# Attention scores over five PSUM banks, with merged turns and inverses on ScalarE, in a fused transformer block

## The chip, the cores and the metric

The kernel runs on all 8 cores of one Trainium2 chip; each core computes one of 8 sequences, with no traffic between cores. The metric is the device time of the slowest core in microseconds (us), the median over runs.

## What is computed

Per core, x is 512 rows of 128 values. A spectral layer, a windowed attention with a gated feed-forward part, and the spectral layer again:

```python
def spectral(x, theta, phi):           # noise terms added to theta and phi
    n = layernorm(x)
    return sqrt((n @ cos(theta))**2 + (n @ sin(phi))**2)

x = x + 0.5 * spectral(x)
y = layernorm(x)
h = y + attention(layernorm(y) * g1 + b1)        # the residual starts from the normed y
x = x + h + ffn(layernorm(h) * g2 + b2)          # silu(n @ w1) * (n @ w3) @ w2, 352 hidden
x = x + 0.5 * spectral(x)

# attention: 16 heads of 8 values, rotary positions,
mask = (j <= i) & (i - j <= 128)
probs = softmax(where(mask, q @ k.T / sqrt(8), -big))
```

## The kernel before

The four tiles of 128 rows come in three units (first, second, and third with fourth). Each engine has one queue of its own, written out by hand as a list of calls at the end of its block (GpSimd L310 to 330, ScalarE L484 to 612, VectorE L768 to 866, TensorE L1062 to 1187), and semaphores join the queues. An engine works strictly in the order of its list, so a call whose semaphore isn't there yet holds all behind it. There is no planner in the code: the order is the list.

**Attention.** Queries are cut in 16 blocks of 32 rows, each with a window of at most 160 keys. A score matrix has 128 partitions (4 heads of a quad x 32 queries) and there are 4 quads of heads. Blocks are worked in 5 groups (`GROUPS`, L42: four blocks, then four times three), a quad of a group in one PSUM bank of 512 columns: `SCORE_BANK` is S0 to S3 for quads 0 to 3 (L142). For each group and quad the steps are

- `mask` (L941): TensorE writes -1e30 and zeros at the corners; it must wait until the exponential of the bank's last user is done (L951);
- `score` (L959): 4 products per block, in all four banks, quad by quad inside a block;
- `maximum` (L699): VectorE reduces each block of the bank, negated, to `nmax`, or to `nmax_offset` for the pairs in `OFFSET` (L55);
- `shift` (L982): TensorE adds the negated maximum to the bank. For pairs in `OFFSET` there is none: ScalarE takes the maximum as the bias of one exponential per block (`exp_blocks`, L417) in place of one for the bank (`exp`, L409);
- `turn` (L706): VectorE transposes the probabilities in 32x32 blocks into `prob_T`;
- `weigh` (L992): TensorE multiplies by the values of a whole tile of 128 queries, with a column of ones that sums the probabilities. A tile needs the turns of the last group that holds one of its blocks (`LAST_GROUP`, L46).

The first group's blocks have 32, 64, 96 and 128 keys, each laid out in 128 columns (512 in all).

**After it.** `normalise` (L715) takes the reciprocal of the sums and multiplies, on VectorE. Then, tile by tile: transpose and output product (`attn_T`, `project_out`), `residual`, statistics, `norm2`, `hidden` and `hidden_gate` (w1, w3), the sigmoid made of three activations of ScalarE, `gate`, `project_down`, `sum_x2`, and the second spectral layer (`turned_x2`, `spectral_2`, `square_2`, logarithm and exponential for the root), `x3_`, and a DMA per tile. All square roots, inverses and sigmoids are made with logarithms and exponentials of one table; sines need another one, so ScalarE loads a table once more (L487), behind `sines` and `centred_x`.

**Banks.** `CHAIN_BANK` (L153) holds a tile's weighing and all that follows; `GATE_BANK` (L154) the gate products. `keep_warm` (L872) issues matmuls of 512 columns whose result nobody reads.

## Time and profile before

| | us |
|---|---|
| median of 3 runs | 66.20 |
| lowest, highest | 66.03, 66.22 |
| the profiled execution | 66.22 |
| its span, core 5 (first to last instruction) | 64.4 |
| what lies around the span | 1.8 |
| busy: TensorE, VectorE, ScalarE, GpSimd | 53.3, 48.8, 47.4, 17.6 |

A span runs from the first to the last instruction of a core. Matmuls overlap one another, so TensorE's busy time counts more than it occupies. The durations in the rows include fill and drain that a following instruction of the same engine can overlap; where many stand in a row, the distance from start to start tells what one costs.

### The profile page before, as it was taken

The numbers are of one execution on the slowest core, as the hardware profiler recorded it, in microseconds if no ns is written. First come the engines' busy times: TensorE is split into PE (matmuls) and PEld (weight loads), VectorE is DVE, ScalarE is ACT, GpSimd is POOL, SyncE is SP. The second block draws the span as 40 slices with busy tenths as digits, with TensorE's granted clock in tenths as the row PEclk, the third lists the DMA queues.
The fourth block names the chain that finished last, engine by engine and source line by source line (L and its number), as shares of the span: only waits on it lengthen the run. The fifth ranks groups of instructions, "written<-read, shape, count | busy, mean of one in ns | idle before, by whom it ended". The sixth has DMA issues, their size and how long they took to land.

```text
span 64.4 us, 2463 instructions; the slowest of 8 cores (63.8 to 64.4 us)
## 1 busy us (share of the span) xinstructions
PE 53.3 (83%) x1023; PEld 37.5 (58%) x1023; DVE 48.8 (76%) x132; ACT 47.4 (74%) x141; POOL 17.6 (27%) x38
## 2 busy tenths in 40 slices
PE   0899948697999999999889898939999999799400
PEld 0335625273874865757357785839689799645100
DVE  1239029599899899995999999988997965985640
ACT  2513997989458999680998688683929889997940
POOL 5700162400368059300022600220600078002000
PEclk9999999999999999999999999999999999999998
DMA  0477597100000000000000000000000000000121
GB/s 0 141 192 147 116 313 313 64 0 0 15 5 0 0 0 10 0 10 0 0 0 0 10 0 0 10 0 10 0 10 0 0 10 0 0 0 0 44 76 44
DMA packets 1722, 2.48 MB, mean 39 GB/s; under 512 B 176, under 2 KB 1200, under 8 KB 1712
## 3 DMA queue, kind: packets, MB, share of 16 engines
q1 hardware_dynamic: 1568, 2.07, 11.5%
q10 hardware_dynamic: 144, 0.26, 1.1%
q8 instruction: 8, 0.13, 0.8%
q14 instruction: 2, 0.02, 0.1%
HBM read 2.07 MB, written 0.26 MB: 36 GB/s over the span
## 4 chain that ended last, share of the span: by engine, by line
PE 48%; DVE 19%; ACT 17%; issue 6%; DMA 5%; DVEq 0%
PE ps L1010 9%; PE ps L977 8%; DMA raw<-angles 5%; PE ps L988 5%; PE ps L1050 5%; PE ps L924 5%; DVE nmax L703 5%; ACT mag L335 4%; DVE nmax_offset L703 3%; PE ps L1031 3%; DVE prob_T L713 3%; PE ps L1044 2%; PE ps L937 2%; ACT sq L335 2%; PE ps L956 2%
## 5 line engine op out<-in xcount | busy, mean ns | idle before, releaser
L713 DVE STREAM_TRANSPOSE prob_T<-prob 128x480 f32<-128x480 f32 (+1 forms) x20 | 12.5, 659 | 0.1
L874 PE MATMUL ps<-ident_b 128*128 128x512 bf16 x29 | 10.7, 446 | 1.9 <-POOL ident_b L243 1.9
L335 ACT ACTIVATE prob<-ps 128x480 f32<-128x480 f32 (+1 forms) x14 | 8.1, 580 | 2.3 <-PE ps L988 2.1
L703 DVE TENSOR_REDUCE nmax<-ps 128x3 fp32r<-128x480 f32 (+1 forms) x14 | 8.8, 654 | 0.4 <-PE ps L977 0.3
L1010 PE MATMUL ps<-v_heads,prob_T 128*32 128x36 f32 x560 | 7.4, 202 | 1.0 <-issue 1.0
L1010 PEld LDWEIGHTS ps<-v_heads,prob_T 128*32 128x32 f32 x560 | 6.3, 110 | 3.0 <-issue 1.9
L988 PE MATMUL ps<-nmax,ident_r 128*128 128x480 f32 (+1 forms) x14 | 6.5, 464 | 0.7 <-DVE nmax L703 0.5
L335 ACT ACTIVATE prob<-ps,nmax_offset 128x160 f32<-128x160 f32 x18 | 5.8, 396 | 1.5 <-DVE nmax_offset L703 1.5
L335 ACT ACTIVATE ln_var<-mv,const_col 128x1 f32<-128x1 f32 (+1 forms) x17 | 4.7, 290 | 2.5 <-DVE mv L628 2.4
L977 PE MATMUL ps<-rope,q_heads 32*128 32x160 f32 (+4 forms) x128 | 5.6, 304 | 0.5 <-ACT q_heads L335 0.5
L874 PEld LDWEIGHTS ps<-ident_b 128*128 128x128 bf16 x29 | 3.1, 112 | 4.2 <-POOL ident_b L243 1.9
L977 PEld LDWEIGHTS ps<-rope,q_heads 32*128 32x128 f32 x128 | 4.4, 185 | 1.6 <-DVE rope L692 0.6
L924 PE MATMUL ps<-n1T,qkv_sb 128*128 128x128 f32 (+1 forms) x24 | 4.6, 324 | 0.3 <-ACT n1T L335 0.3
L703 DVE TENSOR_REDUCE nmax_offset<-ps 128x3 f32<-128x480 f32 x6 | 3.9, 644 | 0.7 <-PE ps L977 0.6
L335 ACT ACTIVATE q_heads<-rope,qkv_sb 128x128 f32<-128x128 f32 (+1 forms) x11 | 4.3, 444 | 0.0
L924 PEld LDWEIGHTS ps<-n1T,qkv_sb 128*128 128x128 f32 x24 | 3.5, 190 | 1.4 <-ACT n1T L335 1.0
L304 POOL TENSOR_TENSOR gated<-weighted,sig 128x384 f32<-128x384 f32 x2 | 2.0, 996 | 8.2 <-ACT sig L335 5.1
L988 PEld LDWEIGHTS ps<-nmax,ident_r 128*128 128x128 f32 x14 | 2.7, 193 | 2.2 <-DVE nmax L703 1.6
L1050 PE MATMUL ps<-late_sb,gated 128*128 128x128 f32 x24 | 3.6, 288 | 0.4 <-DVE gated L750 0.3
L1050 PEld LDWEIGHTS ps<-late_sb,gated 128*128 128x128 f32 x24 | 3.0, 193 | 1.1 <-DVE gated L750 1.0
L956 PE MATMUL ps<-corner,ident_b 128*128 128x192 bf16 x16 | 3.3, 251 | 0.4 <-ACT prob L335 0.2
L335 ACT ACTIVATE v_heads<-ps,qkv_sb 128x256 f32<-128x256 f32 x8 | 3.6, 501 | 0.0
(99 smaller groups left out, 112.9 us busy)
## 6 DMA issues: line engine op xcount, KB each, us to landing
late_sb<-late SPq DMA_DIRECT2D x1, 640.0 KB, 6.9
cos_sin<-tables SPq DMA_DIRECT2D x1, 512.0 KB, 5.7
qkv_sb<-qkv SPq DMA_DIRECT2D x1, 358.0 KB, 3.8
raw<-angles ACTq DMA_DIRECT2D x1, 256.0 KB, 3.5
out<-x SPq DMA_DIRECT2D x4, 64.0 KB, 1.6
xt<-x SPq DMA_DIRECT2D x2, 64.0 KB, 3.1
xt<-x SPq DMA_DIRECT2D x1, 128.0 KB, 3.7
```

Source lines behind the costliest of these rows:

```text
L304: g.tensor_tensor(gated[:, t], weighted[:, t], sig[:, t], ALU.mult).then_inc(gated_pool, 1)
L335: return nc.scalar.activation(*a, **k)
L703: v.tensor_reduce((nmax_offset if (g, i) in OFFSET else nmax)[:, g, i, 0:n], SCORE_BANK[i][:, 0:n * cs].rearrange("p (j c) -> p j c", c=cs ...
L713: v.transpose(dst, src).then_inc(turned, 1)
L874: mm(bank.rearrange("p (b n) -> p b n", b=4), ident_b[:, :], ident_b[:].unsqueeze(1).to_broadcast([P, 4, P]), start=True, stop=True)
L924: ins = mm(PROJ_BANK[k][i][:, at + m * n:at + (m + 1) * n], weights, n1T[:, cols(k)], start=True, stop=True)
L956: mm(corners(bank, n), ident_b[:, :], corner[:].unsqueeze(1).to_broadcast([P, n, 2, BQ]), start=True, stop=True, skip_group_check=True)
L977: ins = mm(SCORE_BANK[i][:, (m + 1) * cs - keys:(m + 1) * cs], q_heads[part, j].rearrange("p c n -> p (c n)"), rope[part, 1, low:low + key ...
L988: mm(SCORE_BANK[i][:, 0:n * cs].rearrange("p (j c) -> p j c", c=cs), ident_r[:, :], nmax[:, g, i, 0:n].unsqueeze(2).to_broadcast([P, n, cs ...
L1010: ins = mm(CHAIN_BANK[t][part, VC * i:VC * (i + 1)], prob_T[:, i, at:at + BQ], v_heads[:, key, i, :], start=(key == max(j - TJ, 0)), stop= ...
L1031: ins = mm(CHAIN_BANK[t][:, c * P:(c + 1) * P], w1[:, c * P:(c + 1) * P], n2T[:, tile_cols(t)], start=True, stop=True)
L1050: ins = mm(CHAIN_BANK[t][:, 0:P], gated[:, t, c * P:(c + 1) * P], w2[:, c * P:(c + 1) * P], start=(c == 0), stop=(c == CHUNKS - 1))
```

## The change

It does the following.

- **Five banks in turn.** Group g, quad i uses bank (4g + i) mod 5 of S0 to S3 and OUT_BANK (`score_bank`). The bank's last user is the quad five before, so the masks of group g wait for the last exponential of group g-2 and the first three of g-1. Tile 0's chain bank goes to X, the last one's to S1, and the gate banks move.
- **384 columns in group 0**: the four blocks end at columns 64, 128, 256 and 384 (`FIRST_ENDS`); maximum and shift are done in two parts (`even_parts`).
- **Turns of two quads**: `turn2` transposes two quads in one instruction, for seven of the ten pairs: both of groups 1 to 3, and the first of group 4.
- **Inverses on ScalarE** for tiles 0 to 2: `den_ln` and `den_exp` in place of the reciprocal.
- **OFFSET** has five pairs of groups 3 and 4 in place of six of groups 2 to 4.
- `centred_x` copies on VectorE, no longer on ScalarE.
- 17 fill matmuls go and 4 are new, and all four lists are in another order.

The diff of the functions (blank lines left out):

```diff
@@ -43,6 +43,9 @@
 NG = len(GROUPS)
+FIRST_ENDS = (64, 128, 256, 384)
+
+
 LAST_GROUP = tuple(max(g for g, blocks in enumerate(GROUPS) if blocks[0] < TJ * (t + 1)) for t in range(TILES))
@@ -52,7 +55,10 @@
 NORM1_POOL = 2
-OFFSET = ((2, 0), (2, 2), (3, 0), (3, 2), (4, 0), (4, 2))
+ACT_SUMS = 3
+
+
+OFFSET = ((3, 0), (3, 2), (4, 0), (4, 2), (4, 3))
 def handed_back(g, i):
...
@@ -139,7 +145,11 @@
         ps = ctx.enter_context(nc.psum_tensor("ps", [P, 8, 512], FP32))
         S0, S1, S2, S3, OUT_BANK, TURN_BANK, X, Y = (ps[:, i, :] for i in range(8))
-        SCORE_BANK = (S0, S1, S2, S3)
+        RING = (S0, S1, S2, S3, OUT_BANK)
+
+        def score_bank(g, i):
+
+            return RING[(QUADS * g + i) % len(RING)]
         XT_BANK = (X, OUT_BANK, TURN_BANK)
@@ -150,8 +160,8 @@
         PROJ_BANK = ((OUT_BANK, Y), (Y, Y), (Y, TURN_BANK))
         V_BANK = (X, Y)
-        CHAIN_BANK = (OUT_BANK, TURN_BANK, Y, S0)
-        GATE_BANK = (X, X, S1, S3)
+        CHAIN_BANK = (X, TURN_BANK, Y, S1)
+        GATE_BANK = (S0, S0, S2, S3)
         x_in = tuple(sem(f"x_in_{k}") for k in range(len(UNITS)))
...
@@ -209,7 +219,13 @@
         def layout(g):
-            return GROUPS[g], (P if g == 0 else WIN)
+            return GROUPS[g], (FIRST_ENDS if g == 0 else tuple(WIN * (m + 1) for m in range(len(GROUPS[g]))))
+
+        def even_parts(g):
+
+            if g == 0:
+                return (0, 2, FIRST_ENDS[0], 0), (2, 2, P, FIRST_ENDS[1])
+            return (0, len(GROUPS[g]), WIN, 0),
         def corners(bank, n):
...
@@ -410,22 +426,29 @@
                 act.wait_ge(shifted, handed_back(g, i))
                 if g > 0:
                     act.wait_ge(turned, QUADS * (g - 1) + i + 1)
-                blocks, cs = layout(g)
-                n = len(blocks) * cs
-                activation(prob[:, i, 0:n], SCORE_BANK[i][:, 0:n], ACT.Exp).then_inc(exp_done, 1)
+                n = layout(g)[1][-1]
+                activation(prob[:, i, 0:n], score_bank(g, i)[:, 0:n], ACT.Exp).then_inc(exp_done, 1)
             def exp_blocks(g, i):
                 act.wait_ge(max_done, QUADS * g + i + 1)
                 act.wait_ge(turned, QUADS * (g - 1) + i + 1)
-                blocks, cs = layout(g)
-                for m in range(len(blocks)):
-                    part = slice(m * cs, (m + 1) * cs)
-                    ins = activation(prob[:, i, part], SCORE_BANK[i][:, part], ACT.Exp, bias=nmax_offset[:, g, i, m:m + 1])
+                for m in range(len(GROUPS[g])):
+                    part = slice(m * WIN, (m + 1) * WIN)
+                    ins = activation(prob[:, i, part], score_bank(g, i)[:, part], ACT.Exp, bias=nmax_offset[:, g, i, m:m + 1])
                 ins.then_inc(exp_done, 1)
             def centred_weights():
                 act.wait_ge(spec_c_mm, 1)
                 activation(spec_c[:], MEAN_BANK[:, 0:2 * P], ACT.Copy).then_inc(spec_c_ready, 1)
+
+            def den_ln(t):
+                act.wait_ge(weighed, QUADS * (t + 1))
+                oT = CHAIN_BANK[t][:, 0:HEADS * (HD + 1)].rearrange("p (h e) -> p h e", h=HEADS)
+                activation(rden[:, t], oT[:, :, HD], ACT.Ln).then_inc(den_lns, 1)
+
+            def den_exp(t):
+                act.wait_ge(den_lns, t + 1)
+                activation(rden[:, t], rden[:, t], ACT.Exp, scale=-1.0).then_inc(den_act, 1)
             def attn_T(t):
                 act.wait_ge(attnT_mm, t + 1)
...
                 dve.wait_ge(scores, QUADS * g + i + 1)
-                blocks, cs = layout(g)
-                n = len(blocks)
-                v.tensor_reduce((nmax_offset if (g, i) in OFFSET else nmax)[:, g, i, 0:n], SCORE_BANK[i][:, 0:n * cs].rearrange(
-                    "p (j c) -> p j c", c=cs), AX, ALU.max, negate=True).then_inc(max_done, 1)
+                for m, n, cs, at in even_parts(g):
+                    src = score_bank(g, i)[:, at:at + n * cs].rearrange("p (j c) -> p j c", c=cs)
+                    ins = v.tensor_reduce((nmax_offset if (g, i) in OFFSET else nmax)[:, g, i, m:m + n], src, AX, ALU.max, negate=True)
+                ins.then_inc(max_done, 1)
             def turn(g, i):
-                blocks, cs = layout(g)
-                n = len(blocks)
                 dve.wait_ge(exp_done, QUADS * g + i + 1)
-                j0 = blocks[0]
-                dst = prob_T[:, i, j0 * WIN:(j0 + n) * WIN].rearrange("p (j c) -> p j c", c=WIN)[:, :, WIN - cs:WIN]
-                src = prob[:, i, 0:n * cs].rearrange("p (j c) -> p j c", c=cs)
-                v.transpose(dst, src).then_inc(turned, 1)
+                n = layout(g)[1][-1]
+                at = GROUPS[g][0] * WIN
+                v.transpose(prob_T[:, i, at:at + n], prob[:, i, 0:n]).then_inc(turned, 1)
+
+            def turn2(g, i):
+
+                dve.wait_ge(exp_done, QUADS * g + i + 2)
+                n = layout(g)[1][-1]
+                at = GROUPS[g][0] * WIN
+                v.transpose(prob_T[:, i:i + 2, at:at + n], prob[:, i:i + 2, 0:n]).then_inc(turned, 2)
             def normalise(t):
                 dve.wait_ge(weighed, QUADS * (t + 1))
                 oT = CHAIN_BANK[t][:, 0:HEADS * (HD + 1)].rearrange("p (h e) -> p h e", h=HEADS)
-                v.reciprocal(rden[:, t], oT[:, :, HD]).then_inc(den_done, 1)
-                dve.wait_ge(den_done, t + 1)
+                if t < ACT_SUMS:
+                    dve.wait_ge(den_act, t + 1)
+                else:
+                    v.reciprocal(rden[:, t], oT[:, :, HD]).then_inc(den_dve, 1)
+                    dve.wait_ge(den_dve, t + 1 - ACT_SUMS)
                 dst = attn[:, t].rearrange("p (h d) -> p h d", h=HEADS)
                 v.tensor_tensor(dst, oT[:, :, 0:HD], rden[:, t].unsqueeze(2).to_broadcast([P, HEADS, HD]),
                                 ALU.mult).then_inc(attn_done, 1)
...
@@ -940,26 +973,27 @@
             def mask(g, i):
-                blocks, cs = layout(g)
-                n = len(blocks)
+                bank = score_bank(g, i)
+                user = QUADS * g + i - len(RING)
                 if g == 0 and i == 0:
                     pe.wait_ge(first_made, 1)
                     pe.wait_ge(spec_c_ready, 1)
                 if g == 0 and i > 0:
                     pe.wait_ge(sq_out[0], i)
-                if g > 0:
-                    pe.wait_ge(exp_done, QUADS * (g - 1) + i + 1)
-                bank = SCORE_BANK[i]
-                if cs == P:
-                    mm(bank[:, 0:n * P], ident_b[:, :], first_mask[:].rearrange("p j c -> p (j c)"), start=True, stop=True)
+                if user == -1:
+                    pe.wait_ge(rot_out[0], 1)
+                if user >= 0:
+                    pe.wait_ge(exp_done, user + 1)
+                if g == 0:
+                    mm(bank[:, 0:FIRST_ENDS[-1]], ident_b[:, :], first_mask[:, :], start=True, stop=True)
                 else:
+                    n = len(GROUPS[g])
                     mm(corners(bank, n), ident_b[:, :], corner[:].unsqueeze(1).to_broadcast([P, n, 2, BQ]),
                        start=True, stop=True, skip_group_check=True)
             def score(g):
-                blocks, cs = layout(g)
-                n = len(blocks)
+                blocks, ends = layout(g)
                 if g == 0:
                     pe.wait_ge(roped_dve[1], 1)
                     pe.wait_ge(heads_dve, 1)
@@ -974,20 +1008,20 @@
                     keys = BQ * (j + 1) - low
                     for i in range(QUADS):
                         part = slice(BQ * i, BQ * (i + 1))
-                        ins = mm(SCORE_BANK[i][:, (m + 1) * cs - keys:(m + 1) * cs], q_heads[part, j].rearrange("p c n -> p (c n)"),
+                        ins = mm(score_bank(g, i)[:, ends[m] - keys:ends[m]], q_heads[part, j].rearrange("p c n -> p (c n)"),
                                  rope[part, 1, low:low + keys], start=False, stop=True, skip_group_check=True)
-                        if m == n - 1:
+                        if j == blocks[-1]:
                             ins.then_inc(scores, 1)
             def shift(g, i):
-                blocks, cs = layout(g)
-                n = len(blocks)
                 if g == 0:
                     pe.wait_ge(ident_r_made, 1)
                 pe.wait_ge(max_done, QUADS * g + i + 1)
-                mm(SCORE_BANK[i][:, 0:n * cs].rearrange("p (j c) -> p j c", c=cs), ident_r[:, :],
-                   nmax[:, g, i, 0:n].unsqueeze(2).to_broadcast([P, n, cs]), start=False, stop=True,
-                   skip_group_check=True).then_inc(shifted, 1)
+                for m, n, cs, at in even_parts(g):
+                    dst = score_bank(g, i)[:, at:at + n * cs].rearrange("p (j c) -> p j c", c=cs)
+                    ins = mm(dst, ident_r[:, :], nmax[:, g, i, m:m + n].unsqueeze(2).to_broadcast([P, n, cs]), start=False, stop=True,
+                             skip_group_check=True)
+                ins.then_inc(shifted, 1)
             def weigh(t, i):
...
@@ -1032,14 +1065,9 @@
                 ins.then_inc(up_mm, 1)
             def hidden_gate(t):
+                pe.wait_ge(exp_done, (QUADS * (NG - 1), QUADS * (NG - 1), QUADS * (NG - 1) + 2, QUADS * (NG - 1) + 3)[t])
                 if t == 1:
                     pe.wait_ge(weighted_ready, 1)
-                if t == 0:
-                    pe.wait_ge(vbd_ready, 4)
-                if t == 2:
-                    pe.wait_ge(exp_done, QUADS * (NG - 1) + 2)
-                if t == 3:
-                    pe.wait_ge(exp_done, QUADS * NG)
                 for c in range(CHUNKS):
                     ins = mm(GATE_BANK[t][:, c * P:(c + 1) * P], w3[:, c * P:(c + 1) * P], n2T[:, tile_cols(t)], start=True, stop=True)
```

`first_mask` is laid out anew to match. The new lists, GpSimd's:

```
power(1) power(2) ones_columns() norm1(2) rope_both() rope_one(0) rope_one(1) residual_input(0) residual_input(1)
norm2(0) residual_sum(0) residual_sum(1) norm2(1) residual_input(2) residual_sum(2) residual_input(3) gate(0)
residual_sum(3) gate(1) power_2(0) power_2(1)
```

ScalarE:

```
turned_x(0) sines() turned_x(1) act.preload_act_table_set(...) square() x_ln(0) x_exp(0) mag_ln(0) centred_weights()
mag_exp(0) x_ln(1) turned_x(2) x_exp(1) square(1) x_ln(2) yn_ln(0) yn_exp(0) mag_ln(1) mag_exp(1) square(2) normedT(0)
yn_ln(1) yn_exp(1) y_ln(0) mag_ln(2) x_exp(2) mag_exp(2) normedT(1) split_heads(0,0) split_heads(0,1) split_heads(0,2)
yn_ln(2) yn_exp(2) spread_values(0,0) spread_values(0,1) exp(0,0) exp(0,1) normedT(2) exp(0,2) split_heads(1,0)
split_heads(1,1) split_heads(1,2) split_heads(1,3) exp(0,3) spread_values(0,2) spread_values(0,3) split_heads(2,0)
split_heads(2,1) split_heads(2,2) exp(1,0) exp(1,1) split_heads(2,3) exp(1,2) exp(1,3) y_exp(0) den_ln(0) exp(2,0)
den_exp(0) exp(2,1) exp(2,2) exp(2,3) spread_values(1,0) spread_values(1,1) spread_values(1,2) y_ln(1) attn_T(0)
exp_blocks(3,0) exp(3,1) exp_blocks(3,2) den_ln(1) y_exp(1) den_exp(1) exp(3,3) h_ln(0) h_exp(0) spread_values(1,3)
y_ln(2) attn_T(1) exp_blocks(4,0) normed2T(0) den_ln(2) h_ln(1) exp(4,1) den_exp(2) h_exp(1) exp_blocks(4,2)
exp_blocks(4,3) y_exp(2) attn_T(2) normed2T(1) sigmoid_exp(0) sigmoid_ln(0) sigmoid_out(0) h_ln(2) attn_T(3) h_exp(2)
sigmoid_exp(1) normed2T(2) h_ln(3) h_exp(3) sigmoid_ln(1) sigmoid_out(1) normed2T(3) sigmoid_exp(2) turned_x2(0)
sigmoid_ln(2) x2_ln(0) sigmoid_out(2) sigmoid_exp(3) x2_exp(0) sigmoid_ln(3) turned_x2(1) sigmoid_out(3) square_2(0)
x2_ln(1) mag2_ln(0) square_2(1) mag2_exp(0) x2_exp(1) x2_ln(2) turned_x2(2) mag2_ln(1) turned_x2(3) mag2_exp(1)
x2_exp(2) square_2(2) x2_ln(3) square_2(3) mag2_ln(2) x2_exp(3) mag2_exp(2) mag2_ln(3)
```

VectorE:

```
angle_weights() centred_x() x_stats_(0) x_stats_(1) power() x_stats_(2) x1_(0) x1_stats_(0) norm1(0) x1_(1)
x1_stats_(1) norm1(1) rotate(0,0) rotate(0,1) rope_first(0) x1_(2) last_heads(3) rope_first(1) x1_stats_(2)
rotate_both() maximum(0,0) maximum(0,1) maximum(0,2) turn(0,0) turn(0,1) maximum(0,3) turn(0,2) rotate(2,0) turn(0,3)
maximum(1,0) maximum(1,1) maximum(1,2) maximum(1,3) rotate(2,1) turn2(1,0) turn2(1,2) maximum(2,0) maximum(2,1)
maximum(2,2) maximum(2,3) normalise(0) turn2(2,0) turn2(2,2) maximum(3,0) maximum(3,1) maximum(3,2) residual(0)
maximum(3,3) h_stats_(0) turn2(3,0) normalise(1) turn2(3,2) maximum(4,0) residual(1) maximum(4,1) h_stats_(1)
maximum(4,2) maximum(4,3) turn2(4,0) normalise(2) turn(4,2) turn(4,3) clamp_up(0) residual(2) weight_up(0)
normalise(3) h_stats_(2) clamp_up(1) norm2(2) residual(3) h_stats_(3) weight_up(1) sum_x2(0) norm2(3) clamp_up(2)
x2_stats_(0) weight_up(2) clamp_up(3) sum_x2(1) gate(2) weight_up(3) x2_stats_(1) gate(3) sum_x2(2) x2_stats_(2)
sum_x2(3) x3_(0) x2_stats_(3) x3_(1) power_2(2) power_2(3) x3_(2) x3_(3)
```

TensorE (from the matmuls ahead of the second and third tile's spectral layer on; ahead of them `centred_x` comes behind `turned_x(1)` and a fill matmul, where it came ahead of both):

```
keep_warm(1,S3) spectral(1) spectral(2) mask(0,0) mask(0,1) normedT(0) project(0,0) project(0,1) normedT(1) mask(0,2)
mask(0,3) mask(1,0) project(1,0) project(1,1) score(0) values(0) values(1) shift(0,0) shift(0,1) normedT(2) shift(0,2)
mask(1,1) mask(1,2) project(2,0) mask(1,3) shift(0,3) score(1) project(2,1) shift(1,0) shift(1,1) weigh(0,0)
shift(1,2) weigh(0,1) mask(2,0) weigh(0,2) shift(1,3) mask(2,1) weigh(0,3) mask(2,2) mask(2,3) mask(3,0) score(2)
keep_warm(2,TURN_BANK) values(2) shift(2,0) keep_warm(1,TURN_BANK) shift(2,1) mask(3,1) shift(2,2) shift(2,3)
mask(3,2) mask(3,3) score(3) attn_T(0) keep_warm(1,TURN_BANK) weigh(1,0) mask(4,0) project_out(0) weigh(1,1)
shift(3,1) weigh(1,2) mask(4,1) mask(4,2) weigh(1,3) shift(3,3) mask(4,3) score(4) attn_T(1) weigh(2,0) project_out(1)
weigh(2,1) weigh(2,2) normed2T(0) weigh(2,3) shift(4,1) hidden(0) hidden_gate(0) normed2T(1) weigh(3,0) attn_T(2)
weigh(3,1) project_out(2) weigh(3,2) weigh(3,3) hidden(1) attn_T(3) hidden_gate(1) project_out(3) normed2T(2)
project_down(0) hidden(2) turned_x2(0) normed2T(3) hidden_gate(2) hidden(3) project_down(1) hidden_gate(3)
turned_x2(1) spectral_2(0) project_down(2) spectral_2(1) project_down(3) turned_x2(2) turned_x2(3) spectral_2(2)
spectral_2(3)
```

## Rows read from the trace of the kernel before

**Rows 1.** Cores: the slowest of the eight

```profile
core 5: 64.4 us, clock 0.997
```

**Rows 2.** The page: busy time (share of the span), and two of the slices

```profile
PE 53.3 (83%) x1023; PEld 37.5 (58%) x1023; DVE 48.8 (76%) x132; ACT 47.4 (74%) x141; POOL 17.6 (27%) x38
...
DVE  1239029599899899995999999988997965985640
...
PEclk9999999999999999999999999999999999999998
```

**Rows 3.** Groups by form: turns and exponentials; busy us, mean ns of one

```profile
L713 DVE STREAM_TRANSPOSE prob_T<-prob 128x480 f32<-128x480 f32 x16 | 9.9, 653 | 0.1
...
L335 ACT ACTIVATE prob<-ps,nmax_offset 128x160 f32<-128x160 f32 x18 | 5.8, 396 | 1.5 <-DVE nmax_offset L703 1.5
...
L335 ACT ACTIVATE prob<-ps 128x480 f32<-128x480 f32 x10 | 5.7, 573 | 1.0 <-PE ps L988 0.9
...
L713 DVE STREAM_TRANSPOSE prob_T<-prob 128x512 f32<-128x512 f32 x4 | 2.6, 686 | 0.0
```

**Rows 4.** Timeline of VectorE: start, us until the last ends, instruction, idle before

```profile
24.01 2.35 DVE L703 TENSOR_REDUCE nmax<-ps 128x3 fp32r<-128x480 f32 x4
...
28.84 0.22 DVE L718 RECIPROCAL rden<-ps 128x16 f32<-128x16 f32 x1
...
30.02 0.66 DVE L703 TENSOR_REDUCE nmax_offset<-ps 128x3 f32<-128x480 f32 x1 [0.64 <-PE ps L977]
...
33.46 1.76 DVE L713 STREAM_TRANSPOSE prob_T<-prob 128x480 f32<-128x480 f32 x3
...
38.75 0.54 DVE L740 TENSOR_SCALAR up<-ps 128x384 f32<-128x384 f32 x1
...
39.22 0.28 DVE L727 TENSOR_TENSOR h<-ps,y 128x128 f32<-128x128 f32 x1
...
43.73 0.26 DVE L718 RECIPROCAL rden<-ps 128x16 f32<-128x16 f32 x1 [0.47 <-PE ps L1010]
...
44.82 0.52 DVE L745 TENSOR_TENSOR weighted<-ps,up 128x384 f32<-128x384 f32 x1
...
47.79 0.25 DVE L624 BATCH_NORM_STATS2 st<-h 128x6 f32<-128x128 f32 x1
...
62.02 0.35 DVE L658 SCALAR_TENSOR_TENSOR x<-mag,rstd,x 128x128 f32<-128x128 f32 x1 [0.37 <-ACT mag L335]
```

**Rows 5.** Timeline of TensorE: scores, projection and fill matmuls (L874)

```profile
1.91 2.32 PE L874 MATMUL ps<-ident_b 128*128 128x512 bf16 x5 [1.91 <-POOL ident_b L243]
...
15.64 1.17 PE L977 MATMUL ps<-rope,q_heads 32*128 32x32 f32 x32 [0.45 <-ACT q_heads L335]
...
21.91 1.06 PE L924 MATMUL ps<-n1T,qkv_sb 128*128 128x256 f32 x4
...
22.90 1.10 PE L977 MATMUL ps<-rope,q_heads 32*128 32x160 f32 x24
...
28.08 0.59 PE L874 MATMUL ps<-ident_b 128*128 128x512 bf16 x2
...
28.90 1.10 PE L977 MATMUL ps<-rope,q_heads 32*128 32x160 f32 x24
...
40.20 1.10 PE L977 MATMUL ps<-rope,q_heads 32*128 32x160 f32 x24
```

**Rows 6.** Timeline of ScalarE: start, tail and what waits there

```profile
7.69 0.28 ACT L335 ACTIVATE xT<-ps 128x128 f32<-128x128 f32 x1
...
14.82 0.68 ACT L335 ACTIVATE q_heads<-rope,qkv_sb 128x128 f32<-128x128 f32 x2
...
46.47 0.57 ACT L335 ACTIVATE prob<-ps 128x480 f32<-128x480 f32 x1
...
48.29 0.30 ACT L335 ACTIVATE ln_var<-mv,const_col 128x1 f32<-128x1 f32 x1 [1.26 <-DVE mv L628]
...
61.61 0.31 ACT L335 ACTIVATE mag<-mag 128x128 f32<-128x128 f32 x1
```

348 lines of the change are left out of this document (171 added, 177 removed).

## The prediction

> **What bounds the kernel now.** I read the cores first: the slowest, core 5, takes 64.4 us at a granted clock of 0.997 [rows 1], so no core is held back and one trace stands for all. Its execution took 66.22 us, 1.8 us more than the span, and the median of the runs shown is 66.20 us; the sum below is made against 64.4 and 66.2.
>
> Then the slices: VectorE shows 8 or 9 tenths in nearly all slices from the tenth to the thirtieth, while no engine is at work for much over 83% of the span as a whole [rows 2]. The time therefore has three parts with different limits. Up to the first scores (15.64 us [rows 5]) a chain through the norm runs over all engines. From the first maxima to the last turn (47.79 us, where the statistics of the third tile follow it [rows 4]) VectorE is nearly without a pause: maxima, turns of the probabilities, normalisations. After that 14.6 us of latency chain follow, to the last x3, which starts at 62.02 and takes 0.35 [rows 4]; ScalarE carries most of it.
>
> The reader is to see in the groups by form that one turn of 128x480 takes 653 ns and one of 128x512 takes 686 ns [rows 3]: 33 ns for 32 more columns, so about 1.03 ns a column, and 480 columns are 0.50 us of streaming. Three of them in a row, from 33.46 on, take 1.76 us, 0.59 each [rows 4]. So 0.09 us of a turn is neither streaming nor hidden by its neighbour.
>
> **First scores: -0.25 us.** The copy of xc leaves ScalarE for VectorE (where it lies beside the table load), and the copy of the second transposed tile goes ahead of the table load; it stood behind it at 7.69 and held the first square until 7.86 [rows 6]. That is 0.17 to 0.28 us. Two more logarithms are put off behind the first magnitude. The second tile's norm gets early by more than 1 us by my count, but the scores wait for the three splits of the first tile's queries, of which the last two start at 14.82 [rows 6], and these follow the first rotation, which moves little. I take the 0.25 of the head of the chain: scores at 15.4. Bounds: 0, if rotation and splits give it back, and 0.8.
>
> **Second scores and first maxima of group 1: -1.9 us.** Between the first two score blocks lie 7.26 us (15.64 to 22.90 [rows 5]). Three things leave that stretch. The last projection of the keys, from 21.91 to the scores at 22.90 [rows 5], is issued behind the scores instead of ahead of them: 1.0 us. With the fifth bank the fourth mask of group 1 waits for the third exponential of group 0, no longer for the fourth. And group 0 has 384 columns instead of 512: each maximum (two reductions, of 128 and 256 columns) goes from about 0.62 to 0.5 us, each turn from 0.62 to 0.49, so 0.9 us on VectorE for four of each. No trace shows a reduction split in two; bounds are 0.39 us (384 columns streamed once) and 0.66 (one more fixed part of 0.15, all of it exposed), and I take 0.50, since the neighbour hides most of such a part in these rows. Against this, the values of both first tiles and two spreads on ScalarE now stand ahead of the first exponential and cost it some 0.4. Walking the four queues forward with start-to-start times I get the second scores at about 21.05 and the first maximum of group 1 at 22.1 instead of 24.01 [rows 4]. The rotation of the last keys (0.6 us of VectorE) moves behind these maxima and is added below.
>
> **Groups 1 to 4 on VectorE: -2.0 us, and 1.1 us of other work moved out.** Before, the stretch from 24.01 to 47.79 is 23.8 us [rows 4]. Out of it go
> - clamp, residual and weighting of tiles 0 and 2 (0.47 by the starts 38.75 and 39.22, 0.2, and 0.45 [rows 4]), 1.1 us, which come again in the tail;
> - three reciprocals on VectorE, each with its wait for itself: from 28.84 to 29.09, so 0.25 to 0.29 us each [rows 4], 0.8 us. ScalarE makes them as a logarithm and an exponential (0.35 us for both). Their cover is that ScalarE idled 1.26 us before the logarithm at 48.29 and otherwise has an exponential to make; without cover they would cost 1.0 us there;
> - the bubbles of seven pairs of turns merged into one instruction each, 7 x 0.09 = 0.63 us. The form with two blocks is not in the trace: bounds are 0 (each half pays for itself) and, the other way, a wait for the second exponential of a pair, see the rivals;
> - waits for the scores, 0.64 us at 30.02, and for the weighing, 0.47 at 43.73 [rows 4], 1.1 us. With five banks the scores of the next group start after the third exponential of this one (except where the order puts a mask of the group after next ahead of them), so they are there before VectorE asks. By my walk they are ready 0.2, 0.6 and 1.1 us ahead for groups 2, 3 and 4.
>
> With the rotation added this is 23.8 - 1.1 - 0.8 - 0.63 - 1.1 + 0.6 = 20.8 us, and the last turn ends at 22.1 + 20.8 = 42.9, 4.9 us ahead of the 47.79 of before.
>
> The trace gives 0.09 us for the merge of two turns [rows 3, 4]. The Trainium skill ("VectorE: DVE Perf Modes", section on the TRN2 errata) puts the measured fixed term of an instruction at about 150 cycles, 0.16 us, and says that it is exposed between instructions. By that, seven merges would bring 1.1 us and the sum would be 0.5 us lower; the durations (653 ns for 0.50 us of streaming [rows 3]) agree with the term, the start-to-start time does not, and I go by the latter.
>
> **Masks, shifts, fill matmuls: 0.** TensorE loses 17 fill matmuls and gets 4 new ones; group 0 has two shifts per quad instead of one; group 2 gets two more shifts (its maxima are no offsets now) and group 4 loses one. ScalarE has two triples of biased exponentials less in group 2 and one more in group 4, 0.4 us each. All lie beside VectorE as long as its maxima come first. POOL builds a smaller mask early, where it had waited, and its ones columns move behind two magnitudes; its residual inputs for tiles 2 and 3 now wait for a late inverse, and are due only at the residual of tile 2. No DMA is issued otherwise than before.
>
> **Tail: 0.3 us longer than before, from the last turn on.** Before, ScalarE goes from the end of its last exponential (46.47 + 0.57 = 47.04) to the end of its last instruction (61.61 + 0.31 = 61.92), 14.9 us [rows 6]. The new tail holds 2.2 us of ScalarE work more: the three parts of tile 0's sigmoid (1.5 us), two copies of tiles 1 and 2, an inverse. Of the waits in it (1.26 us at 48.29 alone [rows 6]) I count 1.7 us as filled by that work. So 15.4 us, from a last exponential at about 42.0, 57.4, then x3 of the last tile to 57.8 instead of 62.37. The copies, squares and logarithms at the very end are a chain with no cover, and their new order (square of the third tile behind the fourth copy) moves 0.2 us either way.
>
> **Sum.** 62.37 - 57.8 = 4.6 us. From this I take 0.6 back: in the walk six of the pair turns start within 0.35 us of the exponential that they wait for, and each later link puts VectorE back. So -4.0 us: span 60.4, time 66.2 - 4.0 = **62.2 us**.
>
> **The rivals.**
> - *TensorE and ScalarE become the pace* (0.22). TensorE is busy 83% of the span now and ScalarE 74% [rows 2]; in a span of 60 us they are nearer to full, and both work in order. Then the early scores are given back, and what stays is VectorE's own work, 0.9 + 0.8 + 0.6 us, less a little: 66.2 - 2.0 = 64.2.
> - *The tail closes up* (0.08): ScalarE goes without a wait after its last exponential, 1.6 us better: 60.6. Against it speaks that it waited even at the old start.
> - *Pair turns starve VectorE* (0.06), on the other side. A turn of two quads waits for both exponentials. ScalarE's second one ends 0.46 us later if whole, and 0.85 if made of three blocks of 396 ns, which overlap [rows 3]. Seven pairs, each exposed by a mean of 0.7 us, are +4.9 us: 67.1. From 0.6 us a pair the kernel is slower than before. For it speaks how closely my walk has them; against it, that before each pair but one VectorE has maxima of its own to do.
> - *The clock falls* (0.03). The granted clock stands at 9 tenths or more in every slice but the last [rows 2]. Five fill matmuls at the start, where it worked from idle, took 2.32 us, 0.46 each; later two of them took 0.59, with 0.21 from start to start [rows 5]. The first is the level of 1.2 GHz, the second that of 2.4. If work that now takes TensorE 6 us were done at the lower one, it would by these rows take 13: 69. Against it: the work that stays is squeezed together, and the fills that go stood between dense stretches. The Trainium skill ("TensorE: Matmul & The Clock Gate", section on the HAM clock gate) says that the throttled state is the default and only activity releases it, so fewer fills are a risk; no row here shows it after the start.
> - *Nothing comes of it* (0.03): the gain of the middle is lost in a tail of fixed latency, 66.2.
>
> **Chances.** The forecast has 0.58. Faster is the sum of the forecast, the first and the second rival, 0.88; a difference of under 0.3% (0.2 us, about what a measurement of this kernel can tell) 0.03; slower 0.09. The range from 60.9 to 64.8 holds the forecast, the first rival and part of the uncertainty of the split reductions and the merges (0.9 us together); it leaves out most of the closing tail and the slower cases.
>
> **What would show it.** Right: scores of group 1 near 21 us (22.90 before), of group 2 near 26 (28.90), of group 4 near 35 (40.20 [rows 5]), last turn ended near 43, no wait of VectorE above 0.3 us between; 960-column turns of about 1.15 us each; last exponential near 42; clock at full. Wrong: waits of VectorE for an exponential ahead of the pair turns; ScalarE waiting at the logarithm of the sums; TensorE waiting at a mask; turns of two over 1.3 us; or a tail longer than 16 us from the last exponential.

## The result and the profile after

The changed kernel takes 66.73 us in the median of its runs (66.06 to 67.19) against 66.18 of the kernel before on the same chip; the ratio is 1.0066 (95% interval 1.0042 to 1.009). It is slower by 0.7%, and the forecast was 62.2.

Three cores of the profiled execution (66.82 us) with their granted clocks (the next slowest is core 1), and then from the page the span, the busy times and the slices:

```profile
core 1: 64.6 us, clock 0.983
core 2: 63.9 us, clock 1.000
core 3: 65.0 us, clock 0.957
```

```profile
span 65.0 us, 2455 instructions; the slowest of 8 cores (63.9 to 65.0 us)
PE 53.3 (82%) x1015; PEld 39.0 (60%) x1015; DVE 47.4 (73%) x127; ACT 46.2 (71%) x144; POOL 17.7 (27%) x38
PE   0896959489998999998799989199999999997300
DVE  1249275589889899699899989805968896896540
ACT  2514999896399997406977985229696799969940
PEclk9999999999999999999999999955999999999985
```

TensorE is nearly idle in the 26th slice and VectorE in the 27th, ScalarE in both, and TensorE's clock stands at half, 1.2 GHz, in the 27th and 28th. VectorE on core 3 shows what became of the plan:

```profile
22.42 2.35 DVE L735 TENSOR_REDUCE nmax<-ps 128x3 fp32r<-128x480 f32 x4
27.00 1.18 DVE L749 STREAM_TRANSPOSE prob_T<-prob 128x960 f32<-128x960 f32 x1 [0.54 <-ACT prob L355]
31.14 2.24 DVE L749 STREAM_TRANSPOSE prob_T<-prob 128x960 f32<-128x960 f32 x2 [0.17 <-ACT prob L355]
38.91 0.62 DVE L735 TENSOR_REDUCE nmax_offset<-ps 128x3 f32<-128x480 f32 x1
44.58 1.18 DVE L749 STREAM_TRANSPOSE prob_T<-prob 128x960 f32<-128x960 f32 x1 [2.53 <-ACT prob L355]
45.86 1.23 DVE L742 STREAM_TRANSPOSE prob_T<-prob 128x480 f32<-128x480 f32 x2
```

The first maximum of group 1 starts 1.6 us earlier than before (24.01 [rows 4]), that of group 4 still 2.6 us. Before, on core 5, the latter stood at

```profile
41.51 0.62 DVE L703 TENSOR_REDUCE nmax_offset<-ps 128x3 f32<-128x480 f32 x1
```

Then VectorE waits 2.53 us for an exponential, and that exponential waits for TensorE. TensorE on core 3:

```profile
14.64 1.16 PE L957 MATMUL ps<-n1T,qkv_sb 128*128 128x128 f32 x8 [0.30 <-ACT n1T L355]
15.73 1.17 PE L1011 MATMUL ps<-rope,q_heads 32*128 32x32 f32 x32
21.30 1.10 PE L1011 MATMUL ps<-rope,q_heads 32*128 32x160 f32 x24
27.14 1.10 PE L1011 MATMUL ps<-rope,q_heads 32*128 32x160 f32 x24
31.86 1.10 PE L1011 MATMUL ps<-rope,q_heads 32*128 32x160 f32 x24
37.12 1.10 PE L1011 MATMUL ps<-rope,q_heads 32*128 32x160 f32 x24
...
40.69 0.25 PE L1043 MATMUL ps<-v_heads,prob_T 128*32 128x36 f32 x2
42.36 0.82 PE L1043 MATMUL ps<-v_heads,prob_T 128*32 128x36 f32 x38 [1.42 <-issue]
43.10 0.77 PE L1022 MATMUL ps<-nmax,ident_r 128*128 128x480 f32 x1
43.66 1.49 PE L1064 MATMUL ps<-n2T,late_sb 128*128 128x128 f32 x6
44.95 1.26 PE L1072 MATMUL ps<-n2T,late_sb 128*128 128x128 f32 x6
```

Two matmuls into the weighing of tile 2's last quad it stops for 1.42 us. No engine is named as what it waited for, only "issue". The shift that the exponential needs (L1022) stands behind this weighing. On core 2 the same pause lies at the full clock, and what follows is quicker:

```profile
42.15 0.56 PE L1043 MATMUL ps<-v_heads,prob_T 128*32 128x36 f32 x38 [1.41 <-issue]
42.63 0.47 PE L1022 MATMUL ps<-nmax,ident_r 128*128 128x480 f32 x1
42.94 0.83 PE L1064 MATMUL ps<-n2T,late_sb 128*128 128x128 f32 x6
43.61 0.83 PE L1072 MATMUL ps<-n2T,late_sb 128*128 128x128 f32 x6
```

The last x3 starts at 62.64 on core 3 and 61.51 on core 2. Of these 1.1 us, 0.2 were there already at the fifth scores (36.91 on core 2).

The engines' busy time between the first and the fifth scores, and from there to the end of tile 3's weighing, in the kernel before (core 5) and in the changed one (core 3). The columns are the stretch, its length, then busy time and instructions of TensorE, its weight loads, VectorE, ScalarE and GpSimd, the clock, and DMA:

```profile
15.64:40.20 24.56, 23.44 (x582) 16.56 (x583) 22.92 (x48) 19.15 (x54) 8.11 (x11) 1.00 0.01 3
40.20:48.95 8.75, 7.65 (x330) 6.67 (x329) 7.92 (x19) 5.70 (x18) 1.79 (x2) 1.00 0.02 6
```

```profile
15.73:37.12 21.39, 20.35 (x523) 14.31 (x522) 19.62 (x39) 15.57 (x45) 4.54 (x7) 1.00 0.02 4
37.12:48.78 11.66, 10.06 (x366) 8.60 (x365) 8.20 (x17) 7.68 (x27) 4.40 (x7) 0.85 0.02 4
```

Between the scores TensorE is busy for 95% of the time in both kernels, more than VectorE (93 and 92%). The 3.2 us that this stretch lost, TensorE lost as well. The next stretch takes 2.9 us more and gives nearly all of it back.

Last, the whole by stretches, as means over the eight cores of each profiled execution (core 3 of the changed kernel apart), and for comparison e15_best, the quickest of the versions below. Its pause lies in the second stretch and not in the third.

| us | before | changed, 7 cores | changed, core 3 | e15_best |
|---|---|---|---|---|
| start to the first scores | 15.4 | 15.9 | 15.7 | 15.8 |
| first to fifth scores | 24.6 | 21.4 | 21.4 | 22.2 |
| fifth scores to the end of tile 3's weighing | 8.7 | 10.7 | 11.7 | 8.8 |
| from there to the start of the last x3 | 13.0 | 13.8 | 13.8 | 14.2 |
| sum | 61.7 | 61.8 | 62.6 | 61.0 |

### The profile page after: what moved, and what is told of

It is laid out like the page before. It is cut to its first block, busy times and chain, and to the rows that moved or that the text cites. A ratio compares the mean times of both kernels' runs of the same rounds, so it can differ in the third digit from the quotient of the medians.

```text
span 65.0 us, 2455 instructions; the slowest of 8 cores (63.9 to 65.0 us)
## 1 busy us (share of the span) xinstructions
PE 53.3 (82%) x1015; PEld 39.0 (60%) x1015; DVE 47.4 (73%) x127; ACT 46.2 (71%) x144; POOL 17.7 (27%) x38
## 4 chain that ended last, share of the span: by engine, by line
PE 43%; ACT 36%; issue 6%; DVE 5%; DMA 5%; POOL 1%; DVEq 0%; ACTq 0%
PE ps L1043 12%; PE ps L1011 7%; ACT mag L355 6%; ACT sig L355 6%; DMA raw<-angles 5%; PE ps L1022 5%; ACT prob L355 4%; ACT ln_var L355 4%; PE ps L957 3%; ACT rstd L355 3%; PE ps L1064 3%; ACT sq L355 3%; PE ps L1072 3%; PE ps L991 2%; PE ps L1055 2%
## 5 line engine op out<-in xcount | busy, mean ns | idle before, releaser
L749 DVE STREAM_TRANSPOSE prob_T<-prob 128x960 f32<-128x960 f32 x7 | 8.1, 1169 | 3.5 <-ACT prob L355 3.5
L1043 PE MATMUL ps<-v_heads,prob_T 128*32 128x36 f32 x560 | 8.7, 206 | 1.6 <-issue 1.4
L735 DVE TENSOR_REDUCE nmax<-ps 128x3 fp32r<-128x480 f32 (+2 forms) x19 | 8.9, 521 | 0.4 <-PE ps L1011 0.3
L907 PE MATMUL ps<-ident_b 128*128 128x512 bf16 x16 | 6.3, 481 | 1.9 <-POOL ident_b L259 1.9
L1022 PE MATMUL ps<-nmax,ident_r 128*128 128x480 f32 (+2 forms) x19 | 7.0, 420 | 0.2
L309 POOL TENSOR_SCALAR y<-x,mv,rstd 128x128 f32<-128x128 f32 x4 | 3.2, 793 | 11.1 <-ACT rstd L355 11.1
L957 PE MATMUL ps<-n1T,qkv_sb 128*128 128x128 f32 (+1 forms) x24 | 4.6, 327 | 1.3 <-ACT n1T L355 1.3
L355 ACT ACTIVATE prob<-ps,nmax_offset 128x160 f32<-128x160 f32 x15 | 4.7, 398 | 1.1 <-DVE nmax_offset L735 1.1
L957 PEld LDWEIGHTS ps<-n1T,qkv_sb 128*128 128x128 f32 x24 | 3.3, 190 | 2.3 <-ACT n1T L355 2.0
L1064 PE MATMUL ps<-n2T,late_sb 128*128 128x128 f32 x24 | 4.3, 324 | 0.0
L1022 PEld LDWEIGHTS ps<-nmax,ident_r 128*128 128x128 f32 x19 | 3.3, 194 | 1.3 <-issue 0.4
L1064 PEld LDWEIGHTS ps<-n2T,late_sb 128*128 128x128 f32 x24 | 3.8, 227 | 0.4 <-ACT n2T L355 0.2
L1072 PE MATMUL ps<-n2T,late_sb 128*128 128x128 f32 x24 | 3.8, 299 | 0.0
L907 PEld LDWEIGHTS ps<-ident_b 128*128 128x128 bf16 x16 | 1.7, 119 | 3.4 <-POOL ident_b L259 1.9
```

Of the source, the lines that this page charges most:

```text
L309: g.tensor_scalar(y[:, t], x1[:, t], mv[:, 1, t, 0:1], rstd[:, 1, t:t + 1], ALU.subtract, ALU.mult).then_inc(y_ready, 1)
L355: return nc.scalar.activation(*a, **k)
L735: ins = v.tensor_reduce((nmax_offset if (g, i) in OFFSET else nmax)[:, g, i, m:m + n], src, AX, ALU.max, negate=True)
L749: v.transpose(prob_T[:, i:i + 2, at:at + n], prob[:, i:i + 2, 0:n]).then_inc(turned, 2)
L907: mm(bank.rearrange("p (b n) -> p b n", b=4), ident_b[:, :], ident_b[:].unsqueeze(1).to_broadcast([P, 4, P]), start=True, stop=True)
L957: ins = mm(PROJ_BANK[k][i][:, at + m * n:at + (m + 1) * n], weights, n1T[:, cols(k)], start=True, stop=True)
```

## The experiments

All are the changed kernel with one edit, unless said otherwise. Each ratio is to the kernel before, run beside it on the same chip, so 1.0066 is the mark to compare with; differences to the changed kernel are taken from the ratios, at 66.2 us.

### Which engine sets the pace

**e17_pe** puts work on TensorE alone, behind `score(2)` and behind `attn_T(0)`.

```diff
-            keep_warm(2, TURN_BANK)
+            keep_warm(4, TURN_BANK)
-            keep_warm(1, TURN_BANK)
+            keep_warm(4, TURN_BANK)
```

> The changed kernel with five filling matmuls more on TensorE, two behind score(2) and three behind attn_T(0): 5 x 0.23 = 1.15 us more work by the step from one fill (0.38) to two (0.61). If TensorE's queue is the pace of the changed kernel, the time rises by 0.9 to 1.2 us, to 67.6 to 67.9. If VectorE is, it rises by 0 to 0.4.

68.82 us, ratio 1.0387 (1.0333 to 1.044): 2.1 us more than the changed kernel for 1.15 us put in. The first and the fifth scores on core 2:

```profile
16.13 1.17 PE L1011 MATMUL ps<-rope,q_heads 32*128 32x32 f32 x32
38.62 1.10 PE L1011 MATMUL ps<-rope,q_heads 32*128 32x160 f32 x24
```

Between them lie 22.49 us (22.48 to 22.50 on all eight cores) where the changed kernel has 21.40 (21.39 to 21.41): of the 1.15 us put in, 1.08 came through. The rest of the 2.1 came behind them. The pause grew from 1.42 to 2.15 us, the profiled core ran tile 0's hidden product at 1.49 us again, and in all four executions the slowest core had a mean clock of 0.968 or less. On the seven cores whose clock did not fall the span is 65.5 us in the median, against 64.1 on such cores of the changed kernel.

```profile
41.06 0.92 PE L1043 MATMUL ps<-v_heads,prob_T 128*32 128x36 f32 x78
44.13 0.25 PE L1043 MATMUL ps<-v_heads,prob_T 128*32 128x36 f32 x2 [2.15 <-issue]
```

**e16_dve** puts as much on VectorE alone.

```diff
+                    if (g, i) in ((1, 3), (2, 3)):
+                        v.tensor_reduce(spare[:, g, 0:n], src, AX, ALU.max, negate=True)
```

> The changed kernel with two maxima more on VectorE, (1, 3) and (2, 3) taken twice, the second into a spare tile: 2 x 0.57 = 1.14 us more work ahead of the pair turns of those groups. If VectorE is the pace of the changed kernel, as the prediction had it, the time rises by 1.0 to 1.2 us, to 67.7 to 67.9. If TensorE's queue is, it rises by 0 to 0.4.

67.03 us, ratio 1.0098 (1.0061 to 1.0135): 0.2 us more for 1.14, which the intervals do not tell from nothing. On core 3:

```profile
15.94 1.17 PE L1014 MATMUL ps<-rope,q_heads 32*128 32x32 f32 x32
37.36 1.10 PE L1014 MATMUL ps<-rope,q_heads 32*128 32x160 f32 x24
```

That is 21.42 us, and 21.40 to 21.42 on all eight cores: the 1.14 us on VectorE, all of it ahead of the fifth scores, did not move them. Between the first and the fifth scores TensorE is the pace of the changed kernel. Behind them no run put work on VectorE alone.

**e18_dve_before** makes the same edit in the kernel before.

> The kernel before with the same two maxima more, 1.14 us of VectorE. If VectorE is the pace of the kernel before, as the prediction's rows of a VectorE without waits say, 1.0 to 1.2 us more, 67.2 to 67.4 us. If the two engines share the pace, as e14_384 hints for the first group, 0.4 to 0.9 more; below 0.3 the premise itself was wrong.

66.72 us, ratio 1.0085 (1.0057 to 1.0114): 0.56 us for 1.14, the value between. The stretch between the scores grew by as much, from 24.56 to 25.13 us. VectorE's rows say where:

```profile
30.10 0.66 DVE L707 TENSOR_REDUCE nmax_offset<-ps 128x3 f32<-128x480 f32 x1 [0.36 <-PE ps L981]
35.96 0.66 DVE L707 TENSOR_REDUCE nmax_offset<-ps 128x3 f32<-128x480 f32 x1
```

The maximum of 30.02 [rows 4] starts at 30.10: the reduction added in group 1 vanished in VectorE's wait for the scores (0.64 before) and in the turns ahead of it, which waited less. The one added in group 2 came through in full (35.31 to 35.96). So in the kernel before VectorE set the pace in group 2 and not in group 1.

**e14_384** makes the 384-column first group alone, in the kernel before.

```diff
-            return GROUPS[g], (P if g == 0 else WIN)
+            return GROUPS[g], (FIRST_ENDS if g == 0 else tuple(WIN * (m + 1) for m in range(len(GROUPS[g]))))
```

> The kernel before with only the 384-column first group. By the prediction's prices it takes 128 of 512 columns from the turns, maxima and exponentials of the first group, about 0.9 us of VectorE in all, and if VectorE is the pace of the kernel before the time is 65.3 us (ratio 0.986). If a wait for scores or for TensorE's shift (two matmuls now instead of one) ends last there, what is saved becomes a wait: 65.9 to 66.4 us, ratio 0.996 to 1.003.

66.02 us, ratio 0.9998 (0.9968 to 1.0028). VectorE's rows:

```profile
18.78 0.69 DVE L699 TENSOR_TENSOR rot<-ps,cos_sin 128x512 f32<-128x512 f32 x1 [0.26 <-PE ps L933]
19.92 1.49 DVE L722 STREAM_TRANSPOSE prob_T<-prob 128x384 f32<-128x384 f32 x3
21.98 0.69 DVE L693 TENSOR_TENSOR rot<-ps,cos_sin 128x512 f32<-128x512 f32 x1 [0.57 <-PE ps L933]
23.96 2.35 DVE L715 TENSOR_REDUCE nmax<-ps 128x3 fp32r<-128x480 f32 x4 [0.23 <-PE ps L984]
```

The three turns take 1.49 us where three of 128x512 took 1.89 (at 19.94 before), as priced. The maxima bring less: three of them, in six parts, take 1.68 us (at 16.84) against 1.89, so 0.07 each and not 0.12. But VectorE now waits for the projections (0.26 and 0.57) and for the scores (0.23), and reaches group 1 at 23.96 instead of 24.01 [rows 4]. What was saved is gone before the group ends.

**e5_single** takes the seven pair turns apart again (`turn2(1, 0)` becomes `turn(1, 0)` and `turn(1, 1)`, and so on).

> The changed kernel with each of the seven pair turns as two single turns again. Prediction's price: 7 x 0.09 = 0.6 us more on VectorE. Theory P (TensorE's own work and its pause, not VectorE, set the pace of groups 1 to 4): within 0.3 us of the changed kernel (66.2 to 67.0). Rival V (VectorE sets it, as predicted): 67.1 to 67.5. Rival W (pair turns starve VectorE by waiting for the second exponential): faster than 66.2.

66.40 us, ratio 1.0023 (0.9982 to 1.0064): not slower than with pairs, and the stretch between the first and the fifth scores is 21.40 us as with them. Two pairs in a row take 2.24 us (at 31.14 above), four single turns in a row 2.35 (in e18_dve_before), so a merge brings 0.06 us and not 0.09, and nothing of it shows in the time.

**e6_recip** gives the three inverses back to VectorE (`ACT_SUMS = 0`, without `den_ln` and `den_exp`).

> The changed kernel with all reciprocals on VectorE again, the logarithms and exponentials of the sums left out on ScalarE. Theory P: ScalarE no longer stands for 2 us at the sums of tile 2, but the shift of (4,1) is still behind TensorE's pause, so the exponential of (4,1) starts 0 to 0.3 us earlier; VectorE has 0.8 us more; time 66.3 to 66.9. Rival V: 67.2 or more. Rival (ScalarE's stand at the sums is the cost): under 66.

66.55 us, ratio 1.0054 (1.0024 to 1.0084): no difference that these intervals show, and 21.40 us between the scores again.

**e8_four** takes the fifth bank away: a ring of four and the masks behind the exponentials that free them.

```diff
-        RING = (S0, S1, S2, S3, OUT_BANK)
+        RING = (S0, S1, S2, S3)
```

> The changed kernel with four score banks in place of five (the bank of quad i is S_i), masks moved where they would block. The scores of group g+1 then wait for the fourth exponential of group g. As predicted for the ring: second scores 1 us later and each later group 0.3 to 0.6 us, 67.5 to 69. Theory P (TensorE has other work to do meanwhile): scores of group 4 start under 0.6 us later than 37.1, time 66.6 to 67.3.

70.3 to 70.8 us in five runs, about 4 us more than the changed kernel and more than either expectation. The fifth bank carries this order of the work. Without it TensorE's queue stands at the masks until an exponential frees their bank (on core 0, 3.8 us in nine waits), and the first and fifth scores are 26.0 us apart on six cores, 26.7 on two, instead of 21.4. Between the first and second scores it brings 1.0 us: they are 7.26 us apart in the kernel before, 7.17 in e14_384, 5.58 in the changed kernel and 6.57 here.

### The order of TensorE's queue

**e1_both** puts the shift that VectorE waited for ahead of the weighing, and ScalarE's sums of tile 2 behind the exponentials. **e2_pe** makes the first of the two moves alone, **e3_act** the second.

```diff
+            shift(4, 1)
             weigh(2, 3)
-            shift(4, 1)
...
-            den_ln(2)
-            den_exp(2)
             exp_blocks(4, 2)
+            den_ln(2)
+            den_exp(2)
```

> Both queues: the shift of (4,1) ahead of the last weighing of tile 2 on TensorE, the logarithm and exponential of tile 2's sums behind the exponentials of (4,2) on ScalarE. Theory S (the 1.1 to 1.4 us in which TensorE issues nothing in the weighing of tile 2 lie on the path, because the shift is behind them and the logarithm of the sums holds the exponentials): the pair turn of (4,0) starts near 42 us instead of 44.6, VectorE's wait of 2.5 us is under 0.7, and the time falls by 1.5 to 2.5 us against the changed kernel, to 64.2 to 65.2. Rival T (the tail has a length of its own, set by tile 1's and tile 3's chains): the turn is earlier, but the time falls by less than 0.5 us.

> Only TensorE's shift of (4,1) ahead of the last weighing of tile 2. Theory S: ScalarE still stands at the logarithm of tile 2's sums until the weighing is done near 43, so the pair turn is at most 0.5 us earlier than 44.6 and the time 66.2 to 66.7. Rival (the shift alone was late): as early as with both edits.

> Only ScalarE's logarithm and exponential of tile 2's sums behind the exponentials of (4,2). Theory S: the shift is still issued behind the pause of TensorE, so the exponential of (4,1) starts near 43.7 as before and the time stays at 66.5 to 66.8. Rival (ScalarE's order alone): turn near 42, 64.5 to 65.2.

66.21, 66.17 and 66.88 us; ratios 0.9991 (0.9952 to 1.0029), 0.9999 (0.9972 to 1.0027) and 1.0078 (1.0037 to 1.012). The shift alone is worth 0.4 us by the ratios, ScalarE's order nothing. About half of the 0.4 is the clock: of the ten executions of e2_pe one has a core at 0.970 or less, of those of e1_both none, and of the twenty of the changed kernel twelve, of which more below. In e1_both the wait of VectorE is gone (the pair turn follows at 42.49), and TensorE goes on as follows:

```profile
41.47 0.22 PE L1043 MATMUL ps<-v_heads,prob_T 128*32 128x36 f32 x1
42.57 0.56 PE L1043 MATMUL ps<-v_heads,prob_T 128*32 128x36 f32 x39 [0.88 <-issue]
43.06 0.94 PE L1064 MATMUL ps<-n2T,late_sb 128*128 128x128 f32 x6
43.83 0.83 PE L1072 MATMUL ps<-n2T,late_sb 128*128 128x128 f32 x6
```

From 42.57 on it has next to no wait up to the end of tile 3's weighing. That end lies 9.96 us behind the fifth scores here, and 10.82 on core 2 of the changed kernel. Of these 0.86 us the shorter pause (0.88 us for 1.41) makes up 0.5.

**e13_shifts** adds to e1_both two moves: `shift(1, 3)` behind `weigh(0, 1)`, `values(2)` behind `shift(2, 3)`.

> e1_both with two more moves on TensorE: shift(1, 3) right behind weigh(0, 1), and values(2) behind shift(2, 3). If the order of TensorE's queue is what VectorE and ScalarE wait for (shifts and scores queued behind weighings), scores(3) and (4) and the exponentials of tile 2 come 0.3 to 0.8 us earlier and the time is 65.2 to 65.9 us. If the pace is set by what TensorE has to do in all between the scores and the last weighing, or by the pause in it, the order changes nothing more: 66.1 us or over, ratio to before 0.998 or more, as e1_both.

66.11 us, ratio 0.9983 (0.9947 to 1.002): as e1_both. More of this order brings nothing.

**e7_tile0** (e1_both with all of tile 0's chain earlier), **e9_hidden1** (that, and `hidden(1)`, `clamp_up(1)` and tile 1's sigmoid earlier) and **e10_hidden1** (the latter on e1_both) pull work of the tail to the front.

> Both edits of the first experiment, and tile 0's chain early again as in the kernel before: its inverse and its normalisation ahead of group 2's maxima, its transposes, output product, residual and norm with groups 2 and 3, its first hidden product behind the last scores, two of its three sigmoid steps ahead of the exponential of (4,1). Theory P with the tail bound by ScalarE (10.7 us without a wait at the end): 1.3 us less work in ScalarE's tail, so 0.7 to 1.3 us less than the first experiment, 64.9 to 65.5. Rival T (the tail is set by the last tile's chain alone): no better than 66.0.

> The kernel with tile 0's chain early, and tile 1's first hidden product ahead of tile 3's weighing (as in the kernel before), with its clamp and its three sigmoid steps ahead of tile 2's norm on ScalarE. Theory L (in every variant so far the end comes 13.9 us after the end of tile 3's weighing, against 13.1 before, because tile 1's hidden product and sigmoid stand behind that weighing and fill ScalarE's last 11 us): the end comes 12.5 to 13.3 us after the weighing, the time falls by 0.5 to 1.2 us against 66.8, to 65.6 to 66.3. Rival (ScalarE's last stretch is the last two tiles' own chain): still 13.9 us, and the hidden product's 0.7 us delays the weighing, 67 or more.

> The same move of tile 1's hidden product, clamp and sigmoid on the kernel of the first experiment (tile 0's chain late). Theory L: the weighing ends some 0.7 us later, the end comes 12.8 to 13.5 us after it, the time is 65.6 to 66.2 against 66.2. Rival: 66.8 or more.

66.81, 67.25 and 67.95 us; ratios 1.0088, 1.0155 and 1.0201, all slower than e1_both. What is pulled ahead stands in the same full queues ahead of tile 3, and the last x3 starts at 62.73, 62.90 and 63.81 instead of 61.35 (the profiled execution of e1_both, 65.52 us, is its quickest). Nor is the tail shorter for it: from the end of tile 3's weighing to that start it takes 13.8, 14.3 and 14.6 us, 13.8 in e1_both. In all four executions of e7_tile0 and three of the four of e10_hidden1 the slowest core is also one with a clock of 0.960 or less.

### The pause

**e4_narrow** makes the five filling matmuls at the start into forty of 64 columns: 35 loads and 35 matmuls more, for the same 2560 columns.

```diff
-            keep_warm(5, OUT_BANK)
+            for _ in range(40):
+                mm(OUT_BANK[:, 0:64], ident_b[:, :], ident_b[:, 0:64], start=True, stop=True)
```

> The first five fill matmuls of 512 columns are made 40 of 64 columns: the same columns, 35 matmuls more ahead of everything. Theory S (TensorE runs out of instructions at a fixed place of its program): the pause moves by 35 matmuls against the program, from behind the second matmul of the last weighing of tile 2 to the ninth or so of the third one, and is as long (1.1 to 1.4 us); time within 0.3 us of the changed kernel. Rival (the pause belongs to the operands, a wait or the values of that weighing): it stays behind the same matmul.

66.31 us, ratio 1.0006 (0.9969 to 1.0043). The pause left tile 2's weighing, but it did not move by 35 matmuls within the work, so that expectation missed. Counting TensorE's loads and matmuls in the order of the trace, the pause falls behind number 1445 or 1446 in the kernel before and in the changed one on all cores, and in e1_both, e13_shifts, e14_384 and e17_pe. In e17_pe ten of the numbers ahead of it are new, and the pause comes five matmuls earlier in the work, in the quad ahead. In e4_narrow it falls behind 1191 (0.5 to 0.8 us, on seven cores) and, up to 0.9 us, behind 1958. The time is 0.4 us less than that of the changed kernel, and no core of the ten executions is under 0.975.

**e12_phase** makes seven of the filling matmuls into 103 of 32 columns, 192 instructions more.

> The changed kernel with seven early fill matmuls of 512 columns made 103 of 32 columns: 96 matmuls, 192 instructions more ahead of everything, with about the same columns. Theory S: the pause leaves the last weighing of tile 2, and pauses come only where 256 instructions end after a quick stretch, at weight load or matmul 1190, 1446, 1702 or 1958 counted with the new ones. If these fall into slow stretches the time is 65.3 to 66.2; if one falls into another weighing, it is about 66.7 as before. Rival (a pause tied to a place in the code): it stays behind the second matmul of that weighing.

The pause falls behind number 1702, with 1.1 to 1.4 us. It did not leave tile 2's last weighing, as had been expected, but it moved there from behind the second product to behind the 34th. That is what counting asks for: 192 instructions more shift the place by 256 less 192, so 64 instructions or 32 products. So its places are 256 numbers apart (1191, 1446, 1702, 1958; within one), and what stands there pays. 67.22 us, ratio 1.0075 (1.0022 to 1.0128), with runs from 66.19 to 70.21, so that the time says little.

**e11_short** leaves out the products of four of the five key blocks in the weighing of tile 2's last quad, so that less stands ahead of the shift.

> The changed kernel, whose weighing of tile 2's last quad leaves out the products with the second to fifth block of keys (32 of 40 matmuls), so that TensorE's program is 64 instructions shorter from there on and the place of the pause (the 1446th weight load or matmul) falls behind hidden products, which take 0.1 us each. Theory S (TensorE runs out of instructions there): no pause of over 0.5 us, the pair turn of (4,0) starts by 43.0, no core falls to 1.2 GHz there, and the time is 64.9 to 65.7 (0.4 us of it for the work left out). Rival (the pause belongs to that weighing, or its loss is absorbed later): the pause stays, or the time is above 66.2.

66.43 us, ratio 1.0012 (0.9968 to 1.0056). The pause stayed behind number 1446 with 1.1 to 1.4 us, since the work left out lay behind it: two of that quad's eight products stand ahead of the pause and six behind.

**e15_best** is e13_shifts with the filling matmuls of e4_narrow.

> e13_shifts with the first five filling matmuls of 512 columns as forty of 64, which moves TensorE's pause from the weighing of tile 2's last quad to one of tile 1 and one ahead of attn_T(3), as in e4_narrow. If the pause ahead of the last tiles costs what e13_shifts still lacks, 0.3 to 0.9 us less than e13_shifts, 64.8 to 65.6 us, and no core's clock falls behind it. If the pause is only moved and costs as much elsewhere, as e13_shifts within 0.2 us.

65.68 us, ratio 0.9935 (0.9905 to 0.9965), the only version faster than the kernel before. That is 0.9 us less than the changed kernel and 0.3 less than e13_shifts, where the intervals just overlap. The pause now falls into tile 1's weighing and ahead of a transposition near the end, here on core 7:

```profile
36.99 0.32 PE L1043 MATMUL ps<-v_heads,prob_T 128*32 128x36 f32 x11 [0.49 <-issue]
48.53 0.33 PE L912 MATMUL ps<-ident,attn 128*128 128x128 f32 x1 [1.01 <-issue]
```

No core's mean clock is under 0.978 in this execution.

## Why the prediction was wrong

**The step that failed** is "masks, shifts, fill matmuls: 0", with its reason, "all lie beside VectorE as long as its maxima come first". It priced VectorE and took TensorE as cover. But the forecast put 19.6 us between the first and the fifth scores (15.4 to 35). Into these has to go what TensorE does there: 20.35 us of busy time after the change, by the windows above, four filling matmuls of 0.21 each included. By these durations it did not fit even without a wait, and the experiments agree: 21.40 us on every core with 1.14 us more on VectorE or without, 22.49 with 1.15 more on TensorE. The same sum could be had from the kernel before: 23.44 us less seven filling matmuls (1.5) less what is moved out.

Step by step, on core 3:
- *First scores -0.25*: 15.73, so +0.1, and +0.5 as a mean of the eight cores (15.4 to 15.9), outside the bounds given. The last split of the first tile's queries on ScalarE ends at 15.46. The scores follow the eight matmuls of the second tile's projection (L957, from 14.64) without a wait: TensorE's own order holds them here too.
- *Second scores, first maxima of group 1 -1.9*: 22.42 for a forecast of 22.1, so -1.6. This held. Of the 1.7 us that the stretch between the first two scores lost, 1.0 go with the fifth bank (e8_four), and the narrow first group alone brings 0.1 (e14_384). The projection behind the scores was not tried alone.
- *Groups 1 to 4*: the seven merges (0.63 priced, 0.4 by the rows) and the inverses (0.8) were saved on VectorE, and the time did not follow (e5_single, e6_recip). The waits counted as gone, 1.1 us, came back as others: 0.54, 0.17, 0.25 and 2.53 us. The fifth scores start at 37.12 and not near 35, 2.1 us late. From there to the end of the last turn 7.9 us were forecast and 9.97 measured, 2.1 more: the pause 1.4, the lower clock behind it most of the rest (9.4 on core 2, with no lower clock).
- *Tail*: from the last turn's end to the last x3's end 14.9 forecast, 15.9 measured (15.5 on core 2), 1.0 more. From the end of tile 3's weighing to the start of the last x3 it is 13.0 us on every core before and 13.8 after, whether the clock fell or not, so 0.8 of the loss lies here. No run shows what makes it.
- These are 5.2 us late, less the reserve of 0.6: 4.6, from 62.2 to the 66.8 of this execution.

**The rivals.** "TensorE and ScalarE become the pace" named the mechanism, and e16_dve and e17_pe show that TensorE does; its price of 64.2 kept 2.0 us of VectorE's own savings, which are worth nothing when VectorE is not the pace. "Pair turns starve VectorE" was wrong: ahead of the whole-bank exponentials ScalarE waits 4.3 us in all, by the page, for shifts of TensorE, and single turns do no better or worse beyond the intervals.

"The clock falls" happened, behind the pause. It decides which executions are slow: in 12 of the 20 of the changed kernel the slowest core is one with a mean clock of 0.970 or less, and they take 66.8 us in the median. In the other 8 no core is under 0.975, and they take 66.4. In the 107 executions of the kernel before that ran beside the experiments no core is under 0.981. On a core the fall costs 0.9 us (65.0 us in the median for 64.1), in the profiled execution 0.4 of the time, since core 1 takes 64.6 with its clock up.

The pause, and not the lack of filling matmuls, goes with the fall. With no more of them than the changed kernel, e1_both, e4_narrow and e15_best show no fall on any core in ten executions each; there the pause is shorter or elsewhere. With five more, and a pause of 1.5 to 2.15 us, the clock fell in all four executions of e17_pe. In the profiled executions of the changed kernel and its variants it fell right behind this pause on eleven cores, where the pause took 1.40 to 2.15 us, and on many with as long a pause it did not. The pause is not the only way: in e7_tile0 the clock of one core fell behind two waits for other engines (0.50 and 1.01 us), and in e8_four that of two cores among the waits at the masks.

**What made it slower and not only equal** is mostly the clock (66.4 us where it held, 66.8 where it fell, 66.2 before): on the seven cores of the profiled execution where it did not fall, the last x3 starts at 61.8 us for 61.7 before. The 3.2 us gained between the scores go in the first scores (0.5), in the stretch with the pause (2.0) and in the tail (0.8). Moving one shift gives 0.4 us of the time back (e2_pe), and moving the pause, with the other moves of e13_shifts, another 0.4 (e15_best). The kernel before had the same pause behind the same number; there it fell into the third quad's weighing, at 0.97 us, and VectorE had turns and maxima left. Even mended, the changed order is only 0.65% faster than the one before: of its 2.4 us between the scores, first scores and tail take 1.6. Why these two grew stays open. TensorE is full up to the fifth scores; a version with less work for TensorE was not tried.

## What to carry to other kernels

Before the busiest engine's savings are counted, shorten the stretch on paper and add up the busy time of each other engine in it: where the sum does not fit, its queue is the new pace and the rest of the saving is lost. Do it by stretch: TensorE's 83% of the whole span hid 95% in this one. To see who sets the pace, put a microsecond of useless work on one engine at a time; to see whether a saving counts, make it alone. Measure between two marks of the work, as between the first and fifth scores here, where eight cores agree within 0.02 us while their spans differ by 1.1. In a queue in order, the instruction that another engine waits for belongs ahead of the work that nobody waits for yet.

## What the runs showed of the hardware

TensorE can stand for lack of instructions. The packets of the instruction queue on core 3 between 30 and 48 us of the changed kernel, in 40 slices of 0.45 us:

```profile
DMA  0000000000001000000001000000010000000000
GB/s 0 0 0 0 0 0 0 0 0 0 0 0 36 0 0 0 0 0 0 0 0 36 0 0 0 0 0 0 0 36 0 0 0 0 0 0 0 0 0 0
DMA packets 3, 0.05 MB, mean 3 GB/s; under 512 B 0, under 2 KB 0, under 8 KB 0
q8 instruction: 3, 0.05, 1.1%
```

Three packets of 16 KB, the last two at 39.7 and 43.4; the pause ends at 42.36. The packet ahead of the pause landed 1.3 to 1.6 us before the pause ended, on each of the eight cores here and of the eight of e17_pe, whose pauses end 0.6 to 2.0 us later. Together with the places 256 numbers apart this makes the supply the cause of the pause. The Trainium skill ("Runtime: NRT & Kernel Launch", section on instruction fetch mechanics) says that an engine's instruction memory is refilled in blocks of 16 KiB, 256 instructions, and that crossing a boundary is "mostly hidden". The size of the block agrees with the trace. Most crossings are hidden here too: a core of the changed kernel shows one such pause in some 2030 loads and matmuls. In the weighings, where 80 instructions of a quad take 0.50 us, a crossing cost 0.5 to 2.15 us. Why one costs 0.9 and another 2.15 stays open.

The granted clock fell to 1.2 GHz right behind this pause, on core 3 from 42.4 to 45.8 us, and two products of six matmuls took 1.49 and 1.26 us instead of 0.83 each. On core 2 the same pause of 1.41 us was followed by no lower clock.
